# Attention's PSUM banks regrouped into rings of three, with a shared bank for diagonals

### What is the reference?

```python
# layer 1
q, k, v = x @ Wq, x @ Wk, x @ Wv          # x after a layer norm
latent_kv = (k + v) @ W_down_kv
k_rec, v_rec = latent_kv @ W_up_k, latent_kv @ W_up_v
scores = clip(einsum('bhqd,bhkd->bhqk', qh, kh) * scale, -CLAMP, CLAMP)
scores = clip(scores * exp(-LAMBDA_DECAY * TIME_STEP * abs(i - j)), -CLAMP, CLAMP)
out = einsum('bhqk,bhkd->bhqd', softmax(scores), vh)
x = x + layernorm(out @ Wo)
# layer 2
h = x + attention(rmsnorm(x, g1))          # rope on q and k, causal mask
y = h + moe(rmsnorm(h, g2))                # 8 experts, top 2
x = x + layernorm(y)
```

### What does the change do?

The eight banks become a ring of three (`ring`), which first-pass tiles, projections and transposes take in turn by a plan, four tiles of 512 columns for the second pass (`score_b`) and the sums. In the decayed stage a second-pass tile rotates through three of the four; the second copy of the block on the diagonal, which made the tile 640 columns wide, goes for four heads at a time into the fourth, and from there by an exponential of its own into `dups`. In the causal stage the second pass rotates through all four. ScalarE runs each exponential one unit later, after the copies out of the ring. Several projections and sums move by a few units, and the residual gets a buffer of its own instead of sharing `x_in`.

```diff
-SUM_IN_SAME = {8: 0, 12: 1}
-SUM_IN_NEXT = {0: 2, 4: 3}
+SUM_IN_SAME = {10: 0, 14: 1}
+SUM_IN_NEXT = {2: 2, 6: 3}
+FLUSH_AT, HEADS_TURN_AT = 8, 12
+KEYS_AT = (1, 14)
+QUERIES_TURNED_AT, KEYS_TURNED_AT = (1, 8), (2, 2)
+RESULT_TURN_AT, RESULT_AT = (3, 0), (3, 4)
+VALUES_AT = (3, 10)
+RING = 3
+BRING = {DECAYED: 3, CAUSAL: 4}
+DUP = 3
+def ring_plan(ka, kp, kn):
+    plan, last, slot = {}, [None] * RING, 0
+    for g in range(GROUPS):
+        for u in range(UNITS):
+            if ka and (g, u) == (GROUPS - 1, UNITS - RING):
+                slot += -slot % RING
+            for name in ring_users(ka, kp, kn, g, u) + ([("a", g, u)] if ka else []):
+                plan[name] = slot % RING, last[slot % RING]
+                last[slot % RING] = name
+                slot += 1
+    return plan, last
...
-        probs = sb("probs", [P, UNITS, SEQ + P])
+        probs = sb("probs", [P, UNITS, SEQ])
+        dups = sb("dups", [P, QT, HEADS_PER_GROUP, P])
-        residual = x_in
+        residual = sb("residual", [P, QT, D])
-        score_a = [pb(f"score_a{i}", [P, SEQ]) for i in range(2)]
-        score_b = [pb(f"score_b{i}", [P, 2 * SEQ]) for i in range(2)]
+        ring = [pb(f"ring{i}", [P, SEQ]) for i in range(RING)]
+        score_b = [pb(f"score_b{i}", [P, SEQ]) for i in range(4)]
         heads_sum = pb("heads_sum", [P, SEQ])
-        bank = pb("bank", [P, SEQ])
+        def b_bank(grp, u):
+            b, g, par, kind = grp
+            n = 64 * b + UNITS * g + u
+            if kind == CAUSAL:
+                if decayed and isinstance(b, int) and b == decayed and g == 0 and u < BRING[CAUSAL]:
+                    return score_b[u % 4], 64 * b
+                return score_b[u % 4], n + 1 - BRING[CAUSAL]
+            near_end = g == 0 and u < 2 and par == 0
+            return score_b[(UNITS * g + u + par) % 3], n - 1 if near_end else n - 2
...
             def score_minus_max(grp, u):
-                wait(pe, b_exped, n - 1)
+                ps, exped = b_bank(grp, u)
+                wait(pe, b_exped, exped)
...
                 if kind == DECAYED:
-                    nc.tensor.matmul(ps[:, SEQ - cut:SEQ], head_rows(par, K_DOWN, h, ROWS)[:, keys],
-                                     head_rows(par, Q_UP, h, ROWS)[:, 0:cut], start=True, stop=True)
-                    nc.tensor.matmul(ps[:, SEQ:2 * SEQ - P * kt], head_rows(par, K_UP, h, ROWS)[:, keys],
-                                     head_rows(par, Q_DOWN, h, ROWS)[:, P * kt:SEQ], start=True, stop=True)\
-                      .then_inc(b_scored, 1)
+                    def own_keys(i):
+                        own = HEADS_PER_GROUP * g + i
+                        return nc.tensor.matmul(score_b[DUP][:, P * i:P * (i + 1)],
+                                                head_rows(par, K_DOWN, own, ROWS)[:, keys],
+                                                head_rows(par, Q_UP, own, ROWS)[:, keys], start=True, stop=True)
+                    if j == 2:
+                        own_keys(0)
+                        own_keys(2).then_inc(dup_even, 1)
+                    if kt > 0:
+                        nc.tensor.matmul(ps[:, 0:P * kt], head_rows(par, K_DOWN, h, ROWS)[:, keys],
+                                         head_rows(par, Q_UP, h, ROWS)[:, 0:P * kt], start=True, stop=True)
+                    last = nc.tensor.matmul(ps[:, P * kt:SEQ], head_rows(par, K_UP, h, ROWS)[:, keys],
+                                            head_rows(par, Q_DOWN, h, ROWS)[:, P * kt:SEQ], start=True, stop=True)
+                    if j == 3:
+                        pe.wait_ge(dup_even, 16 * b + QT * g + kt + 1)
+                        own_keys(1)
+                        last = own_keys(3)
+                    last.then_inc(b_scored, 1)
...
+            def exponentials(grp, u):
+                b, g, _, kind = grp
+                kt, j = divmod(u, HEADS_PER_GROUP)
+                wide = SEQ if kind == DECAYED else SEQ - P * kt
+                ps, _ = b_bank(grp, u)
+                act.wait_ge(b_scored, 64 * b + UNITS * g + u + 1)
+                if j == 0:
+                    wait(act, pv_done, 16 * b + 4 * g + kt - 3)
+                if j == HEADS_PER_GROUP - 1 and kind == DECAYED:
+                    nc.scalar.activation(dups[:, kt, :, :].rearrange("p j q -> p (j q)"), score_b[DUP][:, :], ACT.Exp)
+                nc.scalar.activation(probs[:, u, 0:wide], ps[:, 0:wide], ACT.Exp).then_inc(b_exped, 1)
...
+                        if late:
+                            exponentials(*late)
+                        late = (now, u) if now else None
...
```

More of the change, by code:

```diff
@@ L221, in max_rows @@
             return near[par][first:first + 3, k, :, :] if k < 2 else far[first:first + 3, k - 2, :, :]
[L223 to L224 removed]
+        ring = [pb(f"ring{i}", [P, SEQ]) for i in range(RING)]
+        ring_bf = [r[:, :].bitcast(BF16) for r in ring]
+        score_b = [pb(f"score_b{i}", [P, SEQ]) for i in range(4)]
         heads_sum = pb("heads_sum", [P, SEQ])
[L226 to L235 removed]
+        def b_bank(grp, u):
[7 more added lines that the diff above has]
+            return score_b[(UNITS * g + u + par) % 3], n - 1 if near_end else n - 2
         sp_passed, dve_passed, pool_passed = sem("sp_passed"), sem("dve_passed"), sem("pool_passed")
@@ L542, in body @@
                                              start=True, stop=True).then_inc(qrot_made, 1)
-                        if (g, u) == (1, 14) and kn:
-                            take_bank(k_taken, p + 1)
-                            nc.tensor.matmul(bank[:, :], wk[kn][:, :], x_t[:, :], start=True, stop=True)\
+                        if (g, u) == KEYS_AT and kn:
+                            at = take(("k", g))
+                            nc.tensor.matmul(ring[at][:, :], wk[kn][:, :], x_t[:, :], start=True, stop=True)\
@@ L546, in body @@
                               .then_inc(k_made, 1)
-                        if (g, u) == (2, 2) and kn == CAUSAL:
-                            take_bank(krot_taken, p - decayed + 1)
-                            nc.tensor.matmul(bank[:, :], wk_rot[:, :, :].rearrange("p h d -> p (h d)"), x_t[:, :],
+                        if (g, u) == KEYS_TURNED_AT and kn == CAUSAL:
+                            at = take(("krot", g))
+                            nc.tensor.matmul(ring[at][:, :], wk_rot[:, :, :].rearrange("p h d -> p (h d)"), x_t[:, :],
@@ L571, in body @@
                         if ka:
-                            score_for_max(b, par, ka, kp, g, u)
+                            score_for_max(b, par, ka, g, u, ring[take(("a", g, u))])
                         if now:
@@ L710, in body @@
+                        if (g, u) == QUERIES_TURNED_AT and kn == CAUSAL:
                             dve.wait_ge(qrot_made, p - decayed + 1)
-                            nc.vector.tensor_tensor(scaled[:, 2, :], bank[:, :], shrink[:, :], ALU.mult)\
+                            nc.vector.tensor_tensor(scaled[:, 2, :], ring[plan["qrot", g][0]][:, :], shrink[:, :], ALU.mult)\
                               .then_inc(qrot_taken, 1)
-                        if (g, u) == (1, 15) and kn == DECAYED:
+                        if (g, u) == KEYS_AT and kn:
@@ L723, in body @@
+                        if (g, u) == KEYS_TURNED_AT and kn == CAUSAL:
+                            dve.wait_ge(krot_made, p - decayed + 1)
+                            nc.vector.tensor_tensor(scaled[:, 3, :], ring[plan["krot", g][0]][:, :], shrink[:, :], ALU.mult)\
+                              .then_inc(krot_taken, 1)
+                        if (g, u) == RESULT_AT and kp == CAUSAL:
                             dve.wait_ge(y_made, q + 1)
@@ L812, in body @@
-                        if (g, u) == (2, 2) and kn == CAUSAL:
-                            dve.wait_ge(krot_made, p - decayed + 1)
-                            nc.vector.tensor_tensor(scaled[:, 3, :], bank[:, :], shrink[:, :], ALU.mult)\
-                              .then_inc(krot_taken, 1)
                         if kn:
```

324 lines of the change are left out of this document (182 added, 142 removed).

### What did one profiled run look like?

The page is one execution under the profiler, slowest core; times in us unless marked ns, Lnnn a source line. Parts: engine busy times, 40 slices in busy tenths (PEclk is TensorE's granted clock), DMA queues, the critical chain, the costliest instruction groups (busy, mean ns, idle before and its releaser), DMA issues. The chain is left out here.

```text
span 3035.6 us, 68379 instructions
## 1 busy us (share of the span) xinstructions
PE 2601.4 (86%) x18825; PEld 1386.0 (46%) x18825; DVE 1998.9 (66%) x6708; ACT 1637.4 (54%) x3060; POOL 952.2 (31%) x1798
## 2 busy tenths in 40 slices
PE   3888888888888888877887878885999999999998
PEld 1233222322222332222222222222888888888887
DVE  3787877877777776666666676663655555555554
ACT  1687777777777776565555555553232232232232
POOL 1454444445454444333333333331000100100100
PEclk9999999999999998897678898776999999999999
DMA  4444443334434542243224234223000000000000
GB/s 106 108 110 127 118 102 98 102 97 113 108 99 108 126 99 58 65 92 71 64 68 95 60 77 89 60 54 90 11 11 15 18 10 14 17 10 14 17 10 8
DMA packets 236839, 206.43 MB, mean 68 GB/s; under 512 B 15874, under 2 KB 223442, under 8 KB 236498
## 3 DMA queue, kind: packets, MB, share of 16 engines
q1 hardware_dynamic: 236498, 202.74, 27.0%
HBM read 107.89 MB, written 92.27 MB: 66 GB/s over the span
## 5 line engine op out<-in xcount | busy, mean ns | idle before, releaser
L614 ACT ACTIVATE probs<-score_b 128x640 f32<-128x640 f32 (+4 forms) x2048 | 1113.9, 568 | 645.9 <-PE score_b L469 370.6
L741 DVE CUSTOM_DVE_ANT_0 junk<-score_a,decay 128x512 bf16<-128x512 f32 x1024 | 683.6, 686 | 227.9 <-PE score_a L446 215.6
L446 PE MATMUL score_a<-near 48*128 48x512 bf16 (+3 forms) x1552 | 568.4, 379 | 238.5 <-DVE maxima L741 156.8
L487 PE MATMUL heads_sum<-probs,values 128*9 128x256 f32 (+3 forms) x6144 | 563.3, 472 | 0.1
L1167 ACT ACTIVATE gated<-gate_ps 128x512 f32<-128x512 f32 x384 | 228.6, 599 | 555.6 <-PE gate_ps L1094 454.1
L446 PEld LDWEIGHTS score_a<-near 48*128 48x128 bf16 x1552 | 146.1, 95 | 800.2 <-DVE maxima L741 558.9
L741 DVE CUSTOM_DVE_ANT_0 junk<-score_a,causal 128x128 bf16<-128x128 f32 (+3 forms) x528 | 252.4, 488 | 206.2 <-PE score_a L446 181.7
L469 PE MATMUL score_b<-near 51*128 51x512 bf16 (+3 forms) x1024 | 312.8, 347 | 79.5 <-ACT probs L614 76.5
L1105 PEld LDWEIGHTS down_ps<-w_down,hidden 128*128 128x128 f32 x3072 | 360.2, 192 | 9.5
L1105 PE MATMUL down_ps<-w_down,hidden 128*128 128x128 f32 x3072 | 360.9, 275 | 0.0
L1289 DVE TENSOR_TENSOR hidden<-up_ps,gated 128x512 f32<-128x512 f32 x384 | 262.2, 690 | 141.8 <-PE up_ps L1094 118.1
(11 more groups left out here) (160 smaller groups left out, 2978.1 us busy)
## 6 DMA issues: line engine op xcount, KB each, us to landing
near<-split_terms SPq DMA_DIRECT2D x128, 384.0 KB, 7.7
split_terms<-parts SPq DMA_DIRECT2D x96, 384.0 KB, 3.0
split_terms<-parts SPq DMA_DIRECT2D x96, 256.0 KB, 3.1
far<-split_terms SPq DMA_DIRECT2D x256, 96.0 KB, 2.4
split_terms<-parts SPq DMA_DIRECT2D x96, 128.0 KB, 3.3
x_in<-in_x SPq DMA_DIRECT2D x32, 256.0 KB, 3.3
near<-max_t SPq DMA_DIRECT2D x256, 6.0 KB
kept_x<-y SPq DMA_DIRECT2D x16, 256.0 KB, 2.9
```

The lines of the kernel that those rows point to most:

```text
L446: nc.tensor.matmul(ps[:, 0:keys], head_rows(par, Q_UP, h, TERM_ROWS)[:, P * qt:P * (qt + 1)], head_rows(par, K_DOWN, h, TERM_ROWS)[:, 0:ke ...
L487: last = nc.tensor.matmul(heads_sum[32 * j:32 * j + HD + 1, first:end], values[par][:, kt, HEADS_PER_GROUP * g + j, :], probs[:, slot, at: ...
L614: nc.scalar.activation(probs[:, u, 0:wide], score_b[u % 2][:, first:first + wide], ACT.Exp).then_inc(b_exped, 1)
L741: nc.vector.tensor_tensor_reduce(out=junk[:, u % 4, 0:keys], in0=ps[:, 0:keys], in1=table, scale=1.0, scalar=NEG, op0=op, op1=ALU.max, acc ...
```

### How long did it take before?

| what | value |
|---|---|
| median of 3 runs | 3050.15 us (3039.44 to 3066.84) |
| the profiled execution | 3037.35 us, span 3035.6 us |
| TensorE busy | 2601.4 us (86%) |
| VectorE busy | 1998.9 us (66%) |
| ScalarE busy | 1637.4 us (54%) |
| GpSimd busy | 952.2 us (31%) |

### Did it help?

Change in run time: +0.43%.

The changed kernel takes 3058.82 us (median of 20 runs, 3037.89 to 3088.06), the kernel before 3044.10 us over 20 runs (3017.93 to 3066.84). The ratio is 1.0043, 95% interval 1.0024 to 1.0062: a small loss, where a gain of 3% was forecast.

What follows compares the result with a forecast made beforehand. TensorE's in-order stream was taken to pace both attention stages. Gains of about 50 us (decayed) and 40 us (causal), together 90 us, took the kernel from 3044.10 us to a predicted 2960 us, 8 times in 10 between 2870 and 3050 us.

Steps and rivals of the forecast that it cites:

- The gain of the decayed stage (50 us): Decayed attention stage: half of 187 us of TensorE idle time returns, less 41 us for small matmuls, about 50 us gained.
- TensorE's idle time ahead of the first-pass scores (187 us over the stage): Decayed stage: TensorE idle 67.3 us in 400 us; taken as 0.18 us a tile, 187 us over 1024 tiles.
- The causal stage (40 us gained): Causal attention stage: of about 63 us of waits for exponentials over 980 us, 40 us taken as gain.
- the waits for exponentials ahead of the two widest forms: Causal second pass: TensorE's waits of 18.4 and 7.3 us in 400 us, about 63 us over 980 us.
- the wait for the next batch's loads: Causal stage: waits for the next batch's loads, 21.3 us in 400 us, do not shrink.
- The small matmuls (41 us): Decayed stage: 0.75 added small matmuls a tile, estimated at 0.04 us a tile, cost 41 us.
- The busier ScalarE (2.8 us a batch, under the pace): Decayed stage: one more exponential per four tiles makes ScalarE about 2.8 us a batch busier, still under the pace.
- The named way to a slower time, other users in the maxima's ring: Some 480 transposes and projections in the maxima's ring could add 144 us, giving 3190 us; slower by over 1%: 0.13.

### Why was the prediction wrong?

The forecast was 2960 us; the changed kernel took 3058.82 us, 1.0043 of before. The main cause: the diff did not only regroup banks, it also moved TensorE's sums over the values, the copy of those sums and the heads' transposes two units later, and in the decayed stage that cost 9.2 us a batch (72.9 against 63.7 us), 138 us over the stage (1146 against 1008 us). With only these places put back the kernel took 2964.56 us, and with them put back in the decayed stage alone 2935.84 us.

- **The gain of the decayed stage (50 us): wrong, and this is the step that failed.** The forecast took TensorE's idle time ahead of the first-pass scores (187 us over the stage), let half of it return and took off the added small matmuls. That idle time did shrink by nearly half, from 67.3 to 36.2 us in 400 us, but the stage grew from 1080 to 1146 us: the sum had no term for the moved sums, copy and transposes, and put them at nothing without a reason, and they cost 138 us. The mechanism, a third bank for each pass, was right: with the places put back the stage takes 1008 us, 72 us less than before, and parting the ring or going back to wide tiles costs 5 to 10 us a batch wherever the sums stand. What the forecast passed over are four constants at the head of the diff. It priced banks and instructions and took the order of each engine's list as given.
- **How the places cost time.** A sum, TensorE's burst of matmuls over `probs` and the values, takes it about 1.1 us. After the change the one of unit 6 stands right ahead of the transposes of the row maxima in unit 7, whose copy is the next entry in ScalarE's list: ScalarE waited 59.0 us for it in a stretch of 900 us, and 7.3 us with the places put back; at the place read closely a finished tile stood behind it. Moving the transposes one unit earlier, ahead of the sum, took about 3 of the 9.2 us back. ScalarE's delay then reached TensorE (49.1 us of waits for exponentials at the diagonals, none there with the places put back), and the next sum was issued ahead of the tile that ScalarE was waiting for. Moving the sums alone back gave 5.5 of the 9.2 us, the copy and the heads' transposes the rest. A second share may belong to the tile right behind a sum: at units 2, 6, 10 and 14 a sum is followed by the tile of its four heads that ends with two more diagonals, and with the sums one unit further on, behind that tile, the batch took 67.8 us. That is argued and not shown: the copy of the sums moved as well, the batch stayed above what this theory wanted, and ScalarE's wait went from the diagonals to other tiles. The last 3.7 us between 67.8 us and the old places were not told apart.
- **What let one wait hold up finished work.** ScalarE stood idle for 1.09 us at a copy while a finished score tile stood behind it in its list. The Trainium skill's page "Perfetto Trace Analysis" (section "Tensor Engine Instruction (MATMUL, LD_WEIGHTS)") says that ScalarE, VectorE and GpSimd run their queues strictly in order. The trace agrees, by that 1.09 us.
- **The causal stage (40 us gained): near in size, but in good part by luck.** It shrank by 60 us, 922 to 862 us, and the waits for exponentials ahead of the two widest forms, on which the forecast rested, went from 18.4 and 7.3 to 0.6 and 0.0 us in 400 us. But with only the places put back these waits were as small (0.8 and 0.0 us), and the stage took 905 us, 17 us less than before. By these profiles the moved places did the rest here: the wait for the next batch's loads, which the forecast said would not shrink, went from 18.9 to 1.7 us in 400 us ahead of the narrowest first-pass tiles and was 17.9 us with the places put back, and the granted clock was 0.88, against 0.83 before and 0.81 with the places put back. How loads and clock share it was not told apart, and the size is uncertain: between the two kernels that differ only in the causal places the totals differ by 29 us, and with the places put back a causal batch took 57.5 and 56.4 us in two kernels, against 53.1 to 56.1 us in nine with the changed ones.
- **The small matmuls (41 us): a third of that.** No row stood behind the 0.04 us a tile. The kernel before, with its matmul cut at the diagonal, took 1.0047 of its time, 14 us.
- **The busier ScalarE (2.8 us a batch, under the pace): right.** The exponentials measure 595 and 589 ns: 64 x 595 + 16 x 589 ns is 47.5 us a batch, 64 x 703 ns was 45.0 us.
- **The named way to a slower time, other users in the maxima's ring: not the cause.** With a bank of their own and two for the maxima the kernel took 3318.85 us.
- **The clock.** In the decayed stage, from 100 us on, TensorE spent 164 us at 1.2 GHz, 48 us before, 55 us with all places put back. At half the rate the 109 us between the first and the last can have cost at most 55 us of the 138 us by which those stages differ, so at least 83 us are not the clock's. TensorE's idle time makes up 46 us of the 138 (1146 less 971 us busy, against 1008 less 879); the rest is busy time, in which the slower clock and modelled ends are mixed. How much the clock carries was not settled: filling the wait at unit 10 left the clock as it was.

### What carries over to other kernels?

When a diff regroups buffers and also moves work along in-order lists, price the moves on their own: look at what each moved burst now stands in front of on its engine, and at which copies another engine has listed ahead of finished work. Try a copy's producer ahead of a long burst, not behind it; here that alone gave about 3 us a batch. And test constants per stage: the same two units lost 9 us a batch in one stage and, if anything, gained some 2 us in the other.

### What did the runs show of the hardware?

The same burst took twice as long at the lower level of TensorE's clock. The granted clock in two stretches of the changed kernel (columns as in the stretches above):

```profile
700.00:702.70 2.70, 2.59 (x31) 1.07 (x29) 2.59 (x13) 1.60 (x4) 1.66 (x5) 1.00 0.02 6
704.80:707.10 2.30, 2.30 (x19) 0.47 (x19) 0.39 (x3) 0.86 (x2) 0.88 (x2) 0.50 0.13 38
```

The sum at 700.15, at 2.4 GHz (1.00), was over when the next matmul started 1.08 us later; the one at 704.82, at 1.2 GHz (0.50), took 2.25 us. Shortly before it TensorE had stood idle for 0.82 us, until 704.28. The Trainium skill's page "TensorE: Matmul & The Clock Gate" (section "A second HAM failure mode: psum-queue depth-cycling") tells of a kernel whose clock goes back and forth when TensorE idles briefly between groups of matmuls. The trace agrees in kind: 36 falls in the decayed stage after the change, 8 before; but adding matmuls in one of the idle places left 33.

Cutting one matmul into two with the same columns cost little: in the kernel before, 48 more matmuls a batch added 0.5 us to a batch by one profile and 14 us to the total, 0.9 us a batch.
